# A first attention step with an order and banks of its own, and zero rows stored eight at a time

**Profiler page.** The page is one execution under the profiler, slowest core; times in us unless marked ns, Lnnn a source line. Parts: engine busy times, 40 slices in busy tenths (PEclk is TensorE's granted clock), DMA queues, the critical chain, the costliest instruction groups (busy, mean ns, idle before and its releaser), DMA issues. The chain is left out here.

```text
span 1060.8 us, 25113 instructions
## 1 busy us (share of the span) xinstructions
PE 881.4 (83%) x8708; PEld 524.4 (49%) x8732; DVE 763.5 (72%) x1531; ACT 674.9 (64%) x1174; POOL 543.4 (51%) x616
## 2 busy tenths in 40 slices
PE   4766788999985899999999999999999998825920
PEld 3443344444442356556655666566556555514710
DVE  5898788888861467777777778777777777574527
ACT  5886956767652377767766776777677767602610
POOL 2452472000027466567666756775676664525740
PEclk9887899999998799999999999999999999966965
DMA  9973020000007311011001110110010010036669
GB/s 317 376 239 109 1 80 1 0 0 0 0 1 267 122 36 32 8 47 47 28 22 44 35 35 20 45 35 25 30 45 25 20 37 15 12 130 201 213 234 384
DMA packets 56497, 87.97 MB, mean 83 GB/s; under 512 B 7153, under 2 KB 29681, under 8 KB 55409
## 3 DMA queue, kind: packets, MB, share of 16 engines
q1 hardware_dynamic: 50288, 70.35, 19.5%
q0 software_dynamic: 3840, 12.59, 3.6%
q10 hardware_dynamic: 2304, 4.20, 1.0%
HBM read 59.06 MB, written 27.79 MB: 82 GB/s over the span
## 5 line engine op out<-in xcount | busy, mean ns | idle before, releaser
L1079 POOL TENSOR_TENSOR sm<-sm,mx 128x512 f32<-128x512 f32 x128 | 130.4, 1040 | 125.5 <-DVE mx L1353 125.5
L1170 ACT ACTIVATE pT<-bank 128x512 f32<-128x512 f32 x256 | 139.3, 601 | 28.2 <-PE bank L1557 23.1
L1348 DVE TENSOR_TENSOR sm<-bank,amask 128x512 f32<-128x512 f32 x128 | 82.3, 684 | 55.2 <-PE bank L1543 54.5
L1358 DVE TENSOR_REDUCE mxa<-bank 128x4 f32<-128x512 f32 x128 | 82.1, 682 | 16.3 <-PE bank L1543 15.9
L649 POOL TENSOR_TENSOR rr<-sc,root 128x1 f32<-128x1 f32 x16 | 8.8, 551 | 163.1 <-DVE sc L751 163.1
L262 PE MATMUL bank<-attn_w,xTp 128*128 128x512 f16 x192 | 75.8, 395 | 10.0 <-ACT qkf L1181 7.5
L1585 PE MATMUL bank<-pT,vaug 128*32 128x128 f32 x2048 | 82.5, 279 | 0.4 <-ACT pT L1170 0.4
L1163 ACT ACTIVATE sm<-sm 128x512 f32<-128x512 f32 x128 | 77.1, 636 | 7.7 <-POOL sm L1079 7.3
L1353 DVE TENSOR_REDUCE mx<-sm 128x4 f32<-128x512 f32 x128 | 81.2, 676 | 0.0
L263 PE MATMUL bank<-attn_w,xTp 128*128 128x512 f16 x192 | 75.3, 392 | 0.0
L264 PE MATMUL bank<-attn_w,xTp 128*128 128x512 f16 x192 | 75.0, 391 | 0.0
(11 more groups left out here) (291 smaller groups left out, 2386.0 us busy)
## 6 DMA issues: line engine op xcount, KB each, us to landing
yrows<-oad SPq DMA_DIRECT2D x32, 256.0 KB, 3.0
attn_w<-yrows SPq DMA_DIRECT2D x16, 512.0 KB, 8.6
w_raw<-experts_dram SPq DMA_DIRECT2D x16, 288.0 KB, 2.9
wsplit<-w_two SPq DMA_DIRECT2D x16, 288.0 KB, 2.1
w_all<-wsplit SPq DMA_DIRECT2D x2, 2304.0 KB, 12.5
x<-x_dram SPq DMA_DIRECT2D x16, 256.0 KB, 6.3
ctxT<-ctxT_dram SPq DMA_DIRECT2D x16, 256.0 KB, 4.5
raw<-ffn_gate_dram SPq DMA_DIRECT2D x4, 1024.0 KB, 8.8
```

The costliest lines, as they stand in the source:

```text
L1079: nc.gpsimd.tensor_tensor(sm4[n % 4][:], sm4[n % 4][:], bc(mx4[n % 4][:].rearrange("p (h a) -> p h a", a=1), [P, 4, P]), ALU.subtract).the ...
L1170: nc.scalar.activation(pT[at % 4][:].rearrange("p h q -> p (h q)"), bank[BP[n % 2]][:], ACT.Copy if n < 8 else ACT.Exp).then_inc(t_out, 1)
L1348: nc.vector.tensor_tensor(sm4[n % 4][:], bank[BS[n % 2]][:].rearrange("p (h k) -> p h k", h=4), bc(amask[b.p][:].rearrange("p (a k) -> p a ...
L1358: nc.vector.tensor_reduce(mxa[:, e, 4 * u:4 * u + 4], bank[BS[e]][:].rearrange("p (h k) -> p h k", h=4), AX, ALU.max)\
```

**Timings so far.**

| | before |
|---|---|
| time, median of 3 (range) | 1063.94 us (1063.18 to 1064.13) |
| the profiled execution: time, span | 1062.57 us, 1060.8 us |
| granted TensorE clock, mean | 0.93 |
| busy: TensorE | 881.4 us (83%) |
| VectorE | 763.5 us (72%) |
| ScalarE | 674.9 us (64%) |
| GpSimd | 543.4 us (51%) |

**Task.**

```python
x = x + _L0_xattn_ref(_layernorm(x), ctx_2048, mask_BxS2_bk0)
x = x + _L0_ffn_ref(_layernorm(x), L0_ffn_w_gate, L0_ffn_w_up, L0_ffn_w_down)
x = x + _L1_xattn_ref(_layernorm(x), mask_Bx1xSxS_fk0, ctx_2048, Wq, Wk, Wv, Wo, gate)
x = x + _L1_ffn_ref(_layernorm(x), gate_w, w1, w2, w3)

def _L1_xattn_ref(h, mask, adapter, Wq, Wk, Wv, Wo, gate):   # 32 heads of 16
    q, k, v = split_heads(h @ Wq), split_heads(h @ Wk), split_heads(h @ Wv)
    q, k = q * cos + rotate_half(q) * sin, k * cos + rotate_half(k) * sin
    w = softmax(q @ k.T * inv_sqrt_d + mask)
    a_k, a_v = split_heads(adapter @ Wk), split_heads(adapter @ Wv)
    a = tanh(gate) * softmax(q @ a_k.T * inv_sqrt_d)
    return (w @ v + a @ a_v).reshape(...) @ Wo

# _L1_ffn_ref: top 2 of 12 experts for each token, at most CAP tokens for an expert,
# weighted outputs added up; what an expert has no room for contributes zero
```

**Modification.** The tables for the rotation, the head gate and the router's weights are loaded in the block before, into buffers held longer. The first step is taken out of the common step and written out for each engine (bA is batch 0, bN batch 1): TensorE makes k in BP[0], v in BP[1] and the two context products in BO[0] and BO[1] right after one another; ScalarE copies q first and takes the tanh later; GpSimd rotates before it sets the constants of `vaug`; the sync engine no longer waits for them. The common steps begin with the second. The zero rows come from a buffer `zeros` instead of `oad`, and go out eight at a time at the end of the sync engine's steps for batches 1 to 4, which are its second to fifth; VectorE no longer waits for them before it writes `oad`.

```diff
+        rope = sb("rope", [P, 4, HD])
+        gwf = sb("gwf", [P, KT, E])
+        tg = sb("tg", [P, H])
...
             def _(sp):
+                sp.dma_start(tg[:], hgate_in.partition_broadcast(P)).then_inc(tab_loaded, 16)
+                sp.dma_start(rope[:].rearrange("p a d -> p (a d)"), rope_in[:, 0:4 * HD]).then_inc(tab_loaded, 16)
+                sp.dma_start(gwf[:], gw_in.rearrange("(k p) e -> p k e", p=P)).then_inc(gw_loaded, 16)
                 for m, w in enumerate((wq_in, wk_in, wv_in, wo_in)):
                     if m >= 2:
                         sp.wait_ge(aw_split, m - 1)
...
+            zeros = sb("zeros", [P, D], F32, part)
...
+            BEGIN = 2
+            ZERO = TOPK * B // 4
+            bA, bN = Batch(None, 0), Batch(None, 1)
...
             def _(sp):
-                sp.dma_start(tg[:], hgate_in.partition_broadcast(P)).then_inc(tab_loaded, 16)
-                sp.dma_start(rope[:].rearrange("p a d -> p (a d)"), rope_in[:, 0:4 * HD]).then_inc(tab_loaded, 16)
-                sp.dma_start(gwf[:], gw_in.rearrange("(k p) e -> p k e", p=P)).then_inc(gw_loaded, 16)
-
                 def step(at):
                     if b := at(0):
-                        settle(sp, vaug_set)
+                        settle(sp, aw_split)
                         wait(sp, ctx_split, b.at(1))
                         sp.dma_start(ctxf[:], ctxT_in[bass.ds(b.at(1), 1), :, :].rearrange("a (k p) m -> p (a k) m", p=P))\
                             .then_inc(s_in[b.p], 16)
                         if b.i is None and b.off == 1:
+                            sp.dma_start(iota[:], rope_in[:, 4 * HD:4 * HD + E]).then_inc(iota_loaded, 16)
                             sp.wait_ge(cleared, 1)
-                            sp.dma_start(iota[:], rope_in[:, 4 * HD:4 * HD + E]).then_inc(iota_loaded, 16)
-                            for n in range(TOPK * B):
-                                sp.dma_start(yrows[n * P:(n + 1) * P, :], oad[:].rearrange("p h d -> p (h d)"))\
-                                    .then_inc(rows_zero, 16)
                     if b := at(5):
-                        settle(sp, vaug_set)
+                        settle(sp, aw_split)
                         sp.wait_ge(p4_lo, b.at(1, 1))
                         sp.dma_start(xrows.rearrange("(b p) d -> b p d", p=P)[bass.ds(b.at(1), 1), :, :]
                                      .rearrange("a p d -> (a p) d"), xs[b.p][:]).then_inc(row_stored[b.p], 16)
                     if b := at(2):
 
-                        settle(sp, vaug_set)
+                        settle(sp, aw_split)
                         sp.wait_ge(mT_out, b.at(1, 1))
                         for n in range(4):
                             row = 64 * (n // 2) + 48 + n % 2
                             sp.dma_start(stT[b.p][0][row:row + 1, :, :], mT[b.p][16 * n:16 * n + 16, :])\
                                 .then_inc(m_in[b.p], 16)
                     if b := at(1):
-                        settle(sp, vaug_set)
+                        settle(sp, aw_split)
                         sp.wait_ge(w_lo, b.at(1, 1))
                         sp.dma_start(wsplit[bass.ds(b.at(1), 1), :, :, :].rearrange("a p j n -> (a p) j n"), w_two[:])\
                             .then_inc(w_stored, 16)
                     if b := at(0):
-                        settle(sp, vaug_set)
+                        settle(sp, aw_split)
                         wait(sp, w_lo, b.at(1))
                         sp.dma_start(w_raw[:], moe_in[bass.ds(b.at(1), 1), :, :].rearrange("a p n -> (a p) n"))\
                             .then_inc(w_loaded, 16)
-                        settle(sp, vaug_set)
+                        settle(sp, aw_split)
                         wait(sp, s_free, b.at(8, -8))
                         sp.dma_start(amask[b.p][:], amaskT[bass.ds(b.at(1), 1), :, :].rearrange("a q k -> (a q) k"))\
                             .then_inc(mask_in[b.p], 16)
+
+                        if b.i is None and 1 <= b.off <= 4:
+                            for n in range(ZERO * (b.off - 1), ZERO * b.off):
+                                sp.dma_start(yrows[n * P:(n + 1) * P, :], zeros[:]).then_inc(rows_zero, 16)
                 run_steps(sp, 5, step, end=LAST)
...
-                nc.gpsimd.memset(oad[:], 0.0).then_inc(cleared, 1)
-                for n, v in enumerate(vaug[0] + vaug[1]):
-                    nc.gpsimd.memset(v[:, :, HD:32], 0.0).then_inc(vaug_set, 1)
-                    pool.wait_ge(vaug_set, 2 * n + 1)
-                    nc.gpsimd.memset(v[:, :, HD:HD + 1], 1.0).then_inc(vaug_set, 1)
...
-                    if b0 and b0.i is None and b0.off == 0:
-                        finish_rstd(pool_chain(pool), late).then_inc(p3_rstd, 1)
+                pool.wait_ge(tab_loaded, 32)
+                lr.start(bA)
+                rotate(bA, 0, 0, q_out, (q_hi, q_lo), q_rot)
+                split_ctx(bA)
+                rotate(bA, 0, 1, q_out, (q_hi, q_lo), q_rot)
+                rotate(bA, 0, 2, q_out, (q_hi, q_lo), q_rot)
+                for piece in range(3):
+                    rotate(bA, 1, piece, k_out, (k_hi, k_lo), k_rot)
+                low_x(pool, bN)
+                for n, v in enumerate(vaug[0] + vaug[1]):
+                    nc.gpsimd.memset(v[:, :, HD:32], 0.0).then_inc(vaug_set, 1)
+                    pool.wait_ge(vaug_set, 2 * n + 1)
+                    nc.gpsimd.memset(v[:, :, HD:HD + 1], 1.0).then_inc(vaug_set, 1)
+                nc.gpsimd.memset(zeros[:], 0.0).then_inc(cleared, 1)
+                split_chunk(bA)
+                finish_rstd(pool_chain(pool), late).then_inc(p3_rstd, 1)
                 pool.wait_ge(tanh_done, 1)
-                run_steps(pool, 5, step, begin=1, end=LAST)
+                run_steps(pool, 5, step, begin=BEGIN, end=LAST)
...
-                act.wait_ge(tab_loaded, 32)
-                nc.scalar.activation(tg[:], tg[:], ACT.Tanh).then_inc(tanh_done, 1)
...
+                def high_ctx(b):
+                    act.wait_ge(s_in[b.p], b.turn(16, 16))
+                    wait(act, av_done, b.at(1, -1))
+                    nc.scalar.activation(ctxp[b.p][0][:], ctxf[:], ACT.Copy).then_inc(ctx_hi, 1)
+
+                def high_chunk(b):
+                    act.wait_ge(w_loaded, b.at(16, 16))
+                    wait(act, w_stored, b.at(16))
+                    nc.scalar.activation(w_two[:, 0, :], w_raw[:], ACT.Copy).then_inc(w_hi, 1)
...
-                run_steps(act, 5, step, large=True, begin=1, end=LAST)
+                copy_qk(bA, 0, q_done, q_out, q_rot)
+                high_ctx(bA)
+                copy_qk(bA, 1, k_done, k_out, k_rot, BP[0])
+                act.wait_ge(tab_loaded, 32)
+                nc.scalar.activation(tg[:], tg[:], ACT.Tanh).then_inc(tanh_done, 1)
+                high_x(act, bN)
+                copy_v(bA, 0, v_done, v_out, BP[1])
+                high(bA, 0, rot[0][:], q_rot, tq_done, q_hi)
+                high(bA, 2, bank[BO[0]][:].rearrange("p (h d) -> p h d", d=HD), ak_done, ta_done, ak_hi)
+                copy_v(bA, 1, av_done, av_out, BO[1])
+                copy_stack(bA, 0, tq_done)
+                copy_stack(bA, 2, ta_done)
+                high(bA, 1, rot[1][:], k_rot, tk_done, k_hi)
+                copy_xT(act, bN, BP[0])
+                high_chunk(bA)
+                run_steps(act, 5, step, large=True, begin=BEGIN, end=LAST)
...
-                        if b.i is None and b.off == 0:
-                            dve.wait_ge(rows_zero, 16 * TOPK * B)
...
-                run_steps(dve, 5, step, begin=1, end=LAST)
+                normalise(dve, bN)
+                low(bA, 0, rot[0][:], q_hi, tq_done, q_lo)
+                low(bA, 2, bank[BO[0]][:].rearrange("p (h d) -> p h d", d=HD), ak_hi, ta_done, ak_lo)
+                copy_stack(bA, 0, tq_done, BP[1])
+                run_steps(dve, 5, step, begin=BEGIN, end=LAST)
...
-                    if u == 0 and b0 and (b0.i is not None or b0.off):
+                    if u == 0 and b0:
...
-                        if b0.i is None and b0.off == 0:
-                            pe.wait_ge(stack_set, 6)
-                            pe.wait_ge(vaug_set, 8)
-                            pe.wait_ge(gw_split, 1)
...
-                run_steps(pe, 5, step, large=True, begin=1, end=LAST)
+                project(BP[0], xTp, 1, k_done)
+                project(BP[1], xTp, 2, v_done)
+                pe.wait_ge(ctx_split, 1)
+                project(BO[0], ctxp[0], 1, ak_done)
+                project(BO[1], ctxp[0], 2, av_done)
+                pe.wait_ge(stack_set, 6)
+                pe.wait_ge(gw_split, 1)
+                pe.wait_ge(q_out, 1)
+                pe.wait_ge(q_hi, 1)
+                pe.wait_ge(q_lo, 1)
+                turn_half(bA, 0, 0, BGEN[1], tq_done)
+                pe.wait_ge(v_out, 1)
+                turn_half(bA, 0, 1, BP[1], tq_done)
+                pe.wait_ge(ak_hi, 1)
+                pe.wait_ge(ak_lo, 1)
```

(37 more changed lines are left out.)

**Estimate beforehand.** The prediction took order, then GpSimd's queue, to set the attention's first step, with no engine full. From 1063.9 us it took 15 for the earlier second step and added 1.5 given back: 1050.4, forecast as 1050.5, between 1047 and 1055.5.

**After the run.** Faster: a run takes 1.6% less time than it did.

| | before | changed |
|---|---|---|
| first comparison, median (range) | 1063.8 us (1063.18 to 1064.13, 4 runs) | 1044.78 us (1042.99 to 1048.39, 4 runs) |
| ratio | | 0.9837, 95% interval 0.9812 to 0.9862 |
| second comparison, another job | 1062.82 us (1059.65 to 1066.58, 19 runs) | 1048.12 us (1047.05 to 1050.11, 4 runs) |
| ratio | | 0.985, 95% interval 0.9819 to 0.988 |
| profiled execution of the first: time, span | 1062.57, 1060.8 us | 1046.24, 1044.4 us |

The changed kernel is faster: by 19.0 us in the first comparison and by 14.7 us in the second.

The account below looks back on a forecast made before the run.

Parts of the forecast that it names:

- 15 us off for the first step: Attention's first step: the second step, which started at 349.42, was predicted to start near 334, some 15 us earlier.
- gave 1.5 back: Second step: GpSimd reaches the second q's rotation about 7 us in, as before; that and the clock return 1 to 2 us.
- GpSimd's queue is what is left: First step after the change: GpSimd's queue starts near 318 us, holds the same 19.32 us of work and sets the length.
- 1 to 2 us of waits for the context's load: First step: added to GpSimd's work, 318 + 19.3 - 5, in estimating the second step's start near 334.
- this term of the sum: GpSimd's first step: chunk split and rstd, 336.19 to 341.14 before, move behind what TensorE needs; 5 us taken off.
- The wait for the copy of q: First step: q's copy stands on ScalarE behind the tanh, which waited 8.85 us for its table; TensorE idled 7.47 us.
- All products share one bank, so each waits for its copy: First step before: products wait in one bank; after, k, v and both context products run back to back in four.
- The slower case: First steps: each eight stores delay a transfer on TensorE's path by 5.4 us, 21.5 in all, giving 1071; slower at 0.03.
- The clock: TensorE's granted clock, 0.84 around the first step; with GpSimd's later rotation it was to give back 1 to 2 us.

**Why the prediction was right in its path and wrong in its size.**

**The outcome and its main cause.** The changed kernel took 1044.78 us against 1063.8, and in a second comparison 1048.12 against 1062.82. In the traces 14.8 us of that lie in the attention's first two steps. The first step, here from the first product of q to the first scores, shrank from 34.3 to 18.7 us, because TensorE no longer waits for the late copy of q and for the one bank: its idle time in the step fell from 14.7 to 3.4 us, and its busy time, at a clock of 1.00 instead of 0.85, from 19.7 to 15.3 us. 0.8 us were given back in the next step. It takes both parts of the change. With the new first step, and the 32 zero stores back in one go ahead of the experts' chunk load, the kernel took 1063.29 us, a ratio of 1.0016 (0.9996 to 1.0036) to the kernel before; with the stores split and the old first step, 1062.73 us, 0.9993 (0.9974 to 1.0011). Each part alone is worth nothing that these runs resolve, the two together about 15 us.

**The forecast was 1050.5 us, between 1047 and 1055.5, and the time lay below it.** It took 15 us off for the first step and gave 1.5 back, 13.5 in all. The traces have 15.6 and 0.8, 14.8 in all; with these two terms the sum gives 1049 us, inside the range. The failed step is a term that the sum put at nothing: what two executions differ by outside these two steps. Of the first comparison's 19.0 us, 14.8 lie in the two steps, 2.1 ahead of the attention in the profiled pair, in layers in which the change alters nothing but three small loads, and 2.7 are the distance by which the medians lie further apart than that pair (1062.57 and 1046.24 us); some 0.5 are lost behind the two steps. The sum and its range were made beside three times of the kernel before that spread over 0.95 us; 19 more spread over 6.9 us. Two executions of the same changed kernel began the attention 3.1 us apart (313.04 and 316.17), with a granted clock of 0.89 and 0.86 in the first 110 us, while their own two steps took 56.83 and 56.85 us. What makes executions differ was not isolated. The second comparison's 14.7 us have none of the extra, and its 1048.12 us lie inside the range. The Trainium skill, TensorE: Matmul & The Clock Gate, "Part 1: The HAM clock gate", says that the number of matmuls that run at the lower clock at a kernel's start varies from run to run, and puts the penalty of that start under 1% of a typical span. The difference seen here is of that order, 3.1 us of 1046, 0.3%; that it is this start's, no run here shows.

**"GpSimd's queue is what is left" held.** The prediction put the second step near 334, 19 us after the first product of q; it came 18.7 us after it. GpSimd worked without a wait from 316.08 until its constants were set at 331.68, and TensorE's last wait, 1.38 us, was for these. The sum had 14.3 us for this work and 1 to 2 us of waits for the context's load; the work took 15.6 us and the waits did not come, so that the total is this close is in part luck. When GpSimd gets q counts beside its sum of work: with the tables loaded late and the tanh and the context ahead of q's copy, the copy came at 324.68 and the kernel lost 4.4 us in the two steps (1052.82 us in all). With the constants first and the same sum of work the trace lost 1.1 us (1048.52 us in all, which the times can't tell from 1048.12). That the chunk split and rstd, 5 us of GpSimd's work, now stand behind the step was not undone alone, so what this term of the sum is worth is not shown.

**The wait for the copy of q was read too narrowly.** The prediction put 7.47 us of idle TensorE down to a tanh waiting for a table. The kernel before has a second wait between the tanh and the copy, 2.21 us for the context's load:

```profile
324.18 0.63 ACT L1245 ACTIVATE ctxp<-ctxf 128x512 f16<-128x512 f32 x1 [2.21 <-DMA ctxf<-ctxT_dram]
```

The sync engine did not issue that load until GpSimd had begun its constants, at 320.97. With the start alone undone and no such condition the load still came late, behind those of the tables, and the wait was 1.94 us. Putting q first on ScalarE steps around both.

**"All products share one bank, so each waits for its copy" held, as a part.** With all products back in one bank the two steps took 4.1 us longer (1053.63 us in all), and 3.3 us of that are waits for copies ahead of three of the products. The Trainium skill, Perfetto Trace Analysis, "Matmul Optimizations", asks that all 8 banks of PSUM be used. The trace agrees as far as it goes, with those 3.3 us for five banks instead of one. The three parts undone one at a time cost 4.4, 4.1 and 1.1 us, one trace each, 9.6 of 14.8; the other 5.2 us, among them what the parts hide of each other and the place of the chunk split and rstd, were not separated.

**The slower case had the stores the wrong way round.** The prediction held the split stores harmless, which is right, with 4.94 to 5.22 us for each eight behind the loads that matter, and feared that eight at a time would hold up a load. It missed that 32 in one go, ahead of the chunk's load, would do so once the first step is short: the queue was busy 21.17 us from 333.53, the chunk's load went out at 355.34, ScalarE stood 17.4 us for it and TensorE 18.0 us. In the kernel before the queue was free at 348.95 and ScalarE came to that chunk at 360.17, which is why the stores looked free there. The change both cuts the stores in four and puts them behind the chunk's load; whether the place alone would do was not run. The Trainium skill, Perfetto Trace Analysis, "What 'DMA-bound' means", names an issuing engine's track solid with DMA slices as a bound of its own. The trace agrees, with those 21.17 us.

**The clock** was expected to take something back. In the first step it went up instead, from 0.85 to 1.00. Before, TensorE stood idle for 7.47 us and eight of its next twelve matmuls took 0.61 to 0.64 us; in the changed kernel no wait in the step was over 1.38 us, and the same matmuls took 0.38 us. In the next step it stayed as it was (0.86 and 0.87).

**What to carry to other kernels.**

When a step is made shorter, look at what its length has hidden so far: list for each issuing queue when it is free and when the next transfer behind it is wanted, and move both by the gain before calling either off the path. Two edits that are worth nothing measurable each can be worth 15 us together, so undoing them one at a time gives the interaction, not a share. Size a range by the scatter of many executions and of both traces ahead of the change, not by three times that happen to agree.

**What the runs showed of the hardware.**

One core's executions of the same program differed by 6.9 us in 19 runs (1059.65 to 1066.58), with mean granted clocks of 0.929 to 0.941 and only a loose relation between the two: the longest run had 0.929, but so had one of 1062.82 us. A stretch with the same matmuls took 71.62 us at a clock of 0.85 and 0.86, and, with only the stores moved, 68.71 us at 0.90 and 0.91, though the medians of the two kernels agreed within 0.1 us. So one trace's stretch can mislead by some 3 us where its clock differs. Two executions of one kernel with nearly the same clock (1.00 in the first step, 0.87 and 0.86 in the next) agreed within 0.3 us in each of the two parts.
